# Attention groups of 48 visits, per-group loads from DRAM, and a node layer whose front runs a group further ahead

### Which function is being tuned?

```python
# layer 0: msg = x[src] * norm; agg = segment_sum(msg, dst); two matrices with gelu
# layer 1
e = relu(sum(concat([Z[src, etype], Z[dst, etype]]) * aw[etype]))
m = segment_max(e, dst)
ex = exp(e - m[dst])
h_out = segment_sum((ex / segment_sum(ex, dst)[dst]) * Z[src, etype], dst)
# layer 2: rst = (1 + eps) * x + segment_sum(x[src], dst); two matrices with relu
# layer 3, four heads
logits = leaky_relu(w_k[src] + w_q[dst] + w_e)   # w_e from edge_attr (206250 x 64)
ex = exp(logits - segment_max(logits, dst)[dst])
out = segment_sum(hn[src] * (ex / segment_sum(ex, dst)[dst]), dst) + bias + x
# after each layer: x = layernorm(x + layer(x))
```

### What does the change do?

`attend` takes groups of 48 visits (34 groups and a last one of 28), with a one-hot buffer that holds a whole group (48) instead of a ring of 16. The masks, the rows of target scores and the edge scores of a group, which lay in SBUF or were gathered by GpSimd in each group, are loaded per group by the sync engine's queue from DRAM, two groups ahead; the masks are stored there once, beside layer 0. The columns of indices for group g+1 wait for the multiplied rows of group g-1 to be made, and no longer for its sums. The edge scores are worked out beside layer 2 instead of layer 0, are gathered in visit order by 13 indirect DMAs in layer 2's `node_layer`, and are stored there as `we_v`. In `node_layer` the input, its transposition and the hidden rows of a group are started one group earlier.

```diff
-EARLY = 2
+S = 48
+GS = -(-VU // S)
...
+        we_v = dram("we_v", (V, P * H))
+        mneg_d = dram("mneg_d", (2, V, P), BF16)
+        cont_d = dram("cont_d", (GS * S,))
+        rel_d = dram("rel_d", (GS * S,))
...
+        def empty_spreads(tsb):
+
+            zero = tsb("zero", [P, V])
+            blank = sem("zero_blank")
+            zeroed = sem("zeroed")
+            flat_out = sem("flat_out")
+
+            def sync(sp):
+                sp.wait_ge(blank, 1)
+                for table, cols in ((spread1, R), (spread3, H)):
+                    rows = table[0:VP, :].rearrange("(p j) r -> p (j r)", p=P)
+                    for n in range(cols):
+                        sp.dma_start(rows[:, n * V:(n + 1) * V], zero[:]).then_inc(zeroed, 16)
+                for way, mneg in enumerate((mneg_f, mneg_b)):
+                    sp.dma_start(mneg_d[way].rearrange("(g q) c -> q g c", q=P), mneg[:]).then_inc(zeroed, 16)
+                for flat, first in ((cont_d, cont), (rel_d, rel_first)):
+                    sp.dma_start(flat[0:V].rearrange("(g q) -> q g", q=P), first[:], allow_slow_non_contiguous=True).then_inc(flat_out, 16)
+                sp.wait_ge(flat_out, 32)
+                for flat, row in ((cont_d, cont_s), (rel_d, rel_s)):
+                    sp.dma_start(row[:], flat.rearrange("(g q) -> q g", q=S)[0:1, :], allow_slow_non_contiguous=True).then_inc(zeroed, 16)
+                sp.wait_ge(zeroed, 16 * (R + H + 4))
+
+            def vector(dve):
+                nc.vector.memset(zero[:], 0.0).then_inc(blank, 1)
+
+            return sync, vector
...
-                for table, cols in ((spread1, R), (spread3, H)):
-                    rows = table[0:VP, :].rearrange("(p j) r -> p (j r)", p=P)
-                    for n in range(cols):
-                        sp.dma_start(rows[:, n * V:(n + 1) * V], zero[:]).then_inc(zeroed, 16)
...
-        def attend(tag, table, idx_tl, row, width, score_at, heads, target, curve, before_first, result_out, own_row=None, edge_scores=None):
+        def attend(tag, table, idx_tl, row, width, score_at, heads, curve, before_first, result_out, own_row=None, edge_scores=False):
...
-            LAST = (0, P // 2), (P // 2, 3 * P // 4), (3 * P // 4, VU - (G - 1) * P)
+            PIECES_OF = S // PIECE
+            LAST = VU - (GS - 1) * S
             with ExitStack() as st:
                 tsb, tps = fresh(nc, st)
-                rows = tsb(f"rows_{tag}", [P, 2, P, width])
-                idx_c = tsb(f"idx_c_{tag}", [P, 2, P], I32)
-                neg_c = tsb(f"neg_c_{tag}", [P, 2, P])
-                hot = tsb(f"hot_{tag}", [P, RING, P])
+                rows = tsb(f"rows_{tag}", [P, 2, S, width])
+                idx_c = tsb(f"idx_c_{tag}", [P, 2, S], I32)
+                neg_c = tsb(f"neg_c_{tag}", [P, 2, S])
+                mneg_c = tsb(f"mneg_c_{tag}", [S, 2, 2, P], BF16)
+                target_c = tsb(f"target_c_{tag}", [S, 2, heads, P])
+                hot = tsb(f"hot_{tag}", [P, S, P])
...
-                    body(0, 0, 0, True)
-                    with engine.Fori(0, G // 2 - 1) as j:
-                        body(1 + 2 * j, 1, j, False)
-                        body(2 + 2 * j, 0, j + 1, False)
-                    body(G - 2, 1, G // 2 - 1, False)
-                    for n, (q0, q1) in enumerate(LAST):
-                        body(G - 1, 0, G // 2, False, G - 1 + n, q0, q1)
+                    body(0, 0, 0, True, S)
+                    with engine.Fori(0, GS // 2 - 1) as j:
+                        body(1 + 2 * j, 1, j, False, S)
+                        body(2 + 2 * j, 0, j + 1, False, S)
+                    body(GS - 2, 1, GS // 2 - 1, False, S)
+                    body(GS - 1, 0, GS // 2, False, LAST)
...
+                        def columns(g, u, n):
+                            nc.scalar.copy(idx_c[:, u, 0:n], idx_tl[:, bass.ds(g * S, n)]).then_inc(chunk_ready, 1)
+                            nc.scalar.copy(neg_c[:, u, 0:n], neg_tl[:, bass.ds(g * S, n)]).then_inc(chunk_ready, 1)
+
+                        def body(g, u, uses, first, n):
+                            if first:
+                                columns(0, 0, S)
+                                columns(1, 1, S)
+                            elif n == S:
+                                act.wait_ge(msg_ready, PIECES_OF * g)
+                                columns(g + 1, 1 - u, LAST if isinstance(g, int) and g == GS - 2 else S)
+                            act.wait_ge(chunk_ready, 2 * (g + 1))
+                            for k in range(0, n, QUAD):
+                                if not first:
+                                    act.wait_ge(summed, 1 + (g - 1) * (S // QUAD) + k // QUAD + 1)
+                                one_hots(act, neg_c[:, u, k:k + QUAD], dist, hot, k, dist_ready, g * (S // QUAD) + k // QUAD, hot_ready)
...
-                        def body(g, u, uses, first, turn=None, q0=0, q1=P):
-                            if q0 > 0:
-                                for k in range(q0, q1):
-                                    pool.indirect_dma_start(rows[:, u, k, 0:row], None, table,
-                                                            bass.IndirectOffsetOnAxis(idx_c[:, u, k:k + 1], 0)).then_inc(gathered_last[q0], 16)
-                                return
-                            want = held(pool, COLUMNS * (g + 1))
+                        def body(g, u, uses, first, n):
+                            want = held(pool, 2 * (g + 1))
                             pool.wait_ge(one, 1)
                             pool.wait_ge(chunk_ready, want)
-                            if edge_scores is not None:
-                                pool.indirect_dma_start(edge_c[:, u], None, edge_scores.rearrange("(t x) -> t x", x=P * heads),
-                                                        bass.IndirectOffsetOnAxis(tile_c[:, u], 0)).then_inc(edge_in[u], 16)
-                            for k in range(q0, q1):
+                            for k in range(n):
...
+                        def body(g, u, uses, first, n):
+                            if not (isinstance(g, int) and g < 2):
+                                sp.wait_ge(diff_ready, g - 1)
+                            for way in range(2):
+                                sp.dma_start(mneg_c[0:n, u, way], mneg_d[way, bass.ds(g * S, n), :]).then_inc(group_in[u], 16)
+                            sp.dma_start(target_c[0:n, u], target_d[0:heads, bass.ds(g * (S * P), n * P)].rearrange("h (q c) -> q h c", c=P))\
+                                .then_inc(group_in[u], 16)
+                            if edge_scores:
+                                sp.dma_start(edge_c[0:n, u], we_v[bass.ds(g * S, n), :]).then_inc(group_in[u], 16)
+
+                        body(0, 0, 0, True, S)
+                        body(1, 1, 0, False, S)
+                        with sp.Fori(1, GS // 2) as j:
+                            body(2 * j, 0, j, False, S)
+                            body(2 * j + 1, 1, j, False, S)
+                        body(GS - 1, 0, GS // 2, False, LAST)
...
+                            pe.wait_ge(gathered[u], 16 * S * uses + 16 * n)
+                            pe.nop(nofuse=True)
                             for h in range(heads):
-                                last = nc.tensor.transpose(work[0:q1, h * P:(h + 1) * P], rows[:, u, 0:q1, score_at + h], ident[:])
+                                last = nc.tensor.transpose(work[0:n, h * P:(h + 1) * P], rows[:, u, 0:n, score_at + h], ident[:])
...
+                if edge_rows:
+                    edge_s = tsb(f"edge_s_{tag}", [P, G, P * H])
+                    edge_in = sem(f"edge_in_{tag}")
+                    edge_out = sem(f"edge_out_{tag}")
...
+                        if edge_rows:
+                            sp.wait_ge(edge_in, 16 * G)
+                            sp.dma_start(we_v.rearrange("(g q) x -> q g x", q=P), edge_s[:]).then_inc(edge_out, 16)
...
+                        if edge_rows:
+                            for g in range(G):
+                                pool.indirect_dma_start(edge_s[:, g], None, we_d.rearrange("(t x) -> t x", x=P * H),
+                                                        bass.IndirectOffsetOnAxis(tile_of[:, g:g + 1], 0)).then_inc(edge_in, 16)
...
-                            if not last:
-
-                                inputs(h[:, 0:BPB], g + 1).then_inc(h_ready, 1)
-                                turn(g + 1)
...
+                            if exists(g + 2):
+                                turn(g + 2)
...
+                        def body(g, first):
                             dve.wait_ge(tx_done, g + 1)
                             nc.vector.tensor_copy(x_t[:], t_ps[:, 0:PAIRS * P]).then_inc(xt_ready, 1)
+                            if exists(g + 3):
+                                inputs(h[:, 0:BPB], g + 3).then_inc(h_ready, 1)
+                            if exists(g + 1):
```

(152 more changed lines are left out.)

240 lines of the change are left out of this document (87 added, 153 removed).

### Where does the old version spend its time?

The page is one execution under the profiler, slowest core; times in us unless marked ns, Lnnn a source line. Parts: engine busy times, 40 slices in busy tenths (PEclk is TensorE's granted clock), DMA queues, the critical chain, the costliest instruction groups (busy, mean ns, idle before and its releaser), DMA issues. The chain is left out here.

```text
span 9156.7 us, 87520 instructions
## 1 busy us (share of the span) xinstructions
PE 3876.9 (42%) x18625; PEld 3688.0 (40%) x18626; DVE 1260.9 (14%) x2488; ACT 3395.8 (37%) x9220; POOL 6448.7 (70%) x6784
## 2 busy tenths in 40 slices
PE   6466656565522342423433333333340433424335
PEld 6465656555422332423433333333340433424324
DVE  7100000000330100101110000000022111112113
ACT  1344343434423342533434343433430433424325
POOL 1677777777577777777747777777756777777774
PEclk7555555555655555555555555555555555555555
DMA  2322222222221111111111111111113111111111
GB/s 59 92 56 56 52 56 52 54 56 55 90 49 27 27 27 26 27 27 27 27 25 26 26 26 26 26 26 26 26 21 73 31 31 31 31 30 32 31 31 24
DMA packets 313469, 353.06 MB, mean 39 GB/s; under 512 B 155647, under 2 KB 188517, under 8 KB 309835
## 3 DMA queue, kind: packets, MB, share of 16 engines
q0 software_dynamic: 217552, 231.94, 14.7%
q1 hardware_dynamic: 95664, 117.96, 4.0%
HBM read 309.69 MB, written 42.24 MB: 38 GB/s over the span
## 5 line engine op out<-in xcount | busy, mean ns | idle before, releaser
L775 POOL DMA_INDIRECT rows_l<-table,idx_c_l x3320 | 3132.4, 943 | 1295.9 <-issue 1011.2
L981 POOL DMA_INDIRECT rows_a<-table,idx_c_a x3200 | 3055.4, 955 | 1048.0 <-issue 1048.0
L568 PE MATMUL acc_l<-rows_l,hot_l 128*128 128x65 f32 x6640 | 1491.9, 415 | 1895.1 <-DMA rows_l<-table,idx_c_l 1884.8
L568 PEld LDWEIGHTS acc_l<-rows_l,hot_l 128*128 128x128 f32 x6640 | 1464.0, 332 | 1930.3 <-issue 1930.3
L568 PE MATMUL acc_a<-msg_a,hot_a 128*128 128x66 f32 (+1 forms) x6640 | 1463.4, 422 | 383.9 <-DVE msg_a L1090 243.0
L568 PEld LDWEIGHTS acc_a<-msg_a,hot_a 128*128 128x128 f32 x6640 | 1429.8, 332 | 422.1 <-issue 422.1
L702 ACT ACTIVATE dist_a<-iota,neg_c_a 128x128 bf16<-128x128 f32 x3320 | 1049.8, 387 | 308.8 <-PE acc_a L568 308.8
L702 ACT ACTIVATE dist_l<-iota,neg_c_l 128x128 bf16<-128x128 f32 x3320 | 1049.4, 386 | 32.7 <-PE acc_l L568 27.3
L736 ACT COPY idx_c_l<-src_tl 128x16 int32 (+1 forms) x208 | 42.3, 204 | 2413.0 <-PE acc_l L568 2389.1
L1151 PE MATMUL work_a<-ident,rows_a 128*128 128x128 f32 (+3 forms) x75 | 23.8, 441 | 2018.1 <-DMA rows_a<-table,idx_c_a 2018.1
L931 ACT ACTIVATE score_a<-score_a 128x128 f32<-128x128 f32 (+1 forms) x30 | 14.1, 469 | 2230.1 <-DVE score_a L1059 2230.1
(11 more groups left out here) (254 smaller groups left out, 2164.7 us busy)
## 6 DMA issues: line engine op xcount, KB each, us to landing
rows_l<-table,idx_c_l POOLq DMA_INDIRECT x3320, 2.5
rows_a<-table,idx_c_a POOLq DMA_INDIRECT x3320, 2.5
feat<-edge_attr SPq DMA_DIRECT2D x25, 1125.0 KB
feat<-edge_attr SPq DMA_DIRECT2D x25, 937.5 KB
table<-stage SPq DMA_DIRECT2D x49, 260.0 KB, 2.1
spread<-zero SPq DMA_DIRECT2D x12, 832.0 KB, 14.2
starts_l<-spread SPq DMA_DIRECT2D x2, 3328.0 KB, 11.5
target<-target_d SPq DMA_DIRECT2D x5, 832.0 KB, 9.1
```

The source lines that it names most:

```text
L568: return nc.tensor.matmul(acc[:, bass.ds(at, row.shape[-1])], hot, row, start=False, stop=True, skip_group_check=True)
L775: pool.indirect_dma_start(rows[:, s, k, 0:D], None, table, bass.IndirectOffsetOnAxis(idx_c[:, s, k:k + 1], 0))\
L981: pool.indirect_dma_start(rows[:, u, k, 0:row], None, table, bass.IndirectOffsetOnAxis(idx_c[:, u, k:k + 1], 0)).then_inc(gathered[u], 16)
```

### What were the times without the change?

| | before |
|---|---|
| median time | 9161.08 us |
| profiled execution, its own time | 9158.47 us |
| span of the profiled execution | 9156.7 us |
| GpSimd (POOL) busy | 6448.7 us, 70% |
| TensorE (PE) busy | 3876.9 us, 42% |
| ScalarE (ACT) busy | 3395.8 us, 37% |
| VectorE (DVE) busy | 1260.9 us, 14% |
| gathers of `gather_sum` | 3320, busy 3132.4 us, mean 943 ns, idle just before them 1295.9 us |
| gathers of `attend` (128-visit groups and the first cut) | 3200, busy 3055.4 us, mean 955 ns, idle just before them 1048.0 us |
| DMA | 353.06 MB, mean 39 GB/s |

### Did it help?

New time over old: 0.9856, so faster.

The kernel takes 9031.06 us (median of six runs, 9030.09 to 9032.81) against 9162.97 us for the kernel before (six runs, 9158.54 to 9166.47). The ratio is 0.9856 with a 95% interval of 0.9843 to 0.9869, a gain of 131.9 us or 1.4%.

A forecast was written before the change was run, and what follows sets the result against it. GpSimd's issue of gathers was taken to bound the kernel. 9161 - 70 - 16 - 45 - 15 + 15 + 8 gave about 9038 us, put at 9045 because the pauses may stay in part; range 8985 to 9125 us.

The forecast's parts named there:

- GpSimd's pauses: In the attentions, 3.21 us instead of 0.30 about every 128 gathers, blamed on the 256-gather loop body; 24 gone: -70 us.
- The 13 gathers of edge scores: They leave the attention, -16 us; in the node layer they run before its first scatter.
- The ends: Last gather to closing part in layers 1 and 3: 31 and 38 us expected instead of 45.5 and 69, -45 us.
- The deeper front of the node layers: In the node layers, the deeper front should give about -15 us.
- The move of the edge scores' arithmetic from layer 0 to layer 2: The slowing of neighbouring gathers (1.316 us each in layer 0) moves to layer 2, 0 us.
- More chains beside the gathers: In each attention, 35 maximum chains instead of 15 slow neighbouring gathers, +15 us.
- The shorter lead: 96 gathers of lead instead of 256 end about when layer 1's target rows do, +8 us.
- The strongest way to a slower kernel: Each group boundary stalls GpSimd: 3 us for 44 more, pauses kept, ends gaining nothing, about 9270 us; slower: chance 0.08.

### Why was the prediction right, and where its reasons were not?

The forecast was 9045 us with a range of 8985 to 9125, and faster with a chance of 0.87; 9031.1 us were measured, 131.9 us less than before.

**The main cause is GpSimd's pauses.** The kernel is bound by GpSimd's issue of 6640 gathers, 1.248 us each. In the attentions of the kernel before, each full group of 128 gathers counted on one semaphore, and in front of the 114th GpSimd stood still for 3.3 us instead of 0.3: 24 times, 73 us. Groups of 48 never get that far on one semaphore. In the kernel before, with nothing changed but a second semaphore from the 65th gather of a group on, all 24 pauses vanished and the time fell by 72.6 us (9162.7 to 9090.1), 55% of the whole gain, with groups of 128, their buffers, their loops and the code that was fetched untouched. With the second semaphore from the 121st gather on, all 24 stayed and the time was 9159.3 us (one run).

**The forecast of that term, -70 us, had the size right and the reason wrong.** It took the pauses for a cost of the long unrolled body of 256 gathers. The kernel after with 384 gathers in GpSimd's loop body took 9033.9 us and had none, and layers 0 and 2 with 256 per pass had none. The forecast had compared two loops that differed in length and also in the gathers per semaphore (16 and 128), and named the first. The 13th group of the trace before, 124 gathers in a row on three semaphores and without a pause, could have told the two apart. That the term came out is luck: the new groups are shorter in both ways at once. A shorter loop with 128 gathers on a semaphore, as good by the stated reason, should by these runs have kept the pauses.

**The 13 gathers of edge scores** were forecast to give 16 us by leaving layer 3's attention and to cost nothing in the node layer, where they run before its first scatter. Both held for GpSimd's own time: the attention has 13 gathers of 1.25 us less, 16.2 us, and in the node layer they end 12.6 us before the first scatter, for which GpSimd then waits.

**The ends**, forecast at -45 us, brought 29: 7.4 in layer 1 and 21.6 in layer 3. This term was too large. I had forecast 31 and 38 us from the last gather to the closing part; it was 38.2 and 47.0. Layer 3 by the chain of waits of the kernel after (start, us, what):

```profile
8970.16 7.09 PE acc_a L579 x32
...
8978.21 0.69 DVE score_a L1072
...
8996.48 1.37 issue
8997.85 12.23 PE acc_a L579 x56
```

The last group's rows were asked for by 8964, but the group before it was summed only at 8977.3, because its own chain began at 8932.5; then came 18 us of chain and 13.6 us of multiplication and sums. So the wait for one earlier group is still there, where the kernel before had three cut pieces waiting in a row.

**The deeper front of the node layers**, forecast at -15 us, is worth 22 us: with the old order and all else as in the kernel after, 9056.2 us against 9033.9 for the kernel after with GpSimd's longer loop, which is as fast as the one after. In layer 2's node layer a group of seven blocks takes about 10.3 us instead of 13.7, and the stage 132.9 instead of 153.1; layer 0's took 144.7 instead of 149.4.

**The move of the edge scores' arithmetic from layer 0 to layer 2** was forecast at 0, and for the gathers beside it that is so: those of layer 0 took 2070.9 us with that work beside them and 2072.5 us without. I had read their cost wrongly: the 1.316 us a gather came from a stretch that began at 160 us, and the first gather is at 272. But the term left out the node layers. The last of that arithmetic now runs behind layer 2's last gather and holds up its node layer by 4.1 us, and no longer behind layer 0's. With the order of the node layers put back, layer 2's took 153.1 us against 145.9 before the change, and layer 0's 149.4 against 145.4, together 11 us more. This is why the deeper front shows only as 13.0 and 0.7 us in the two stages of the kernel after. How much of the 11 us the move costs and how much the 13 gathers and the store of the scores, no run separates.

Layer 0's node layer did start its first scatter 3.7 us sooner than before the change, and lost that again in its groups. The granted clock of TensorE, as a mean (0.50 is the lower of its two levels, 1.2 GHz, and 1.00 the upper, 2.4 GHz), was 0.80 in the 85 us of its groups before, with TensorE busy 67 of them, and 0.66 in the same stretch after, with TensorE busy 75. In the three profiled kernels that work out the edge scores beside layer 0 it was 0.75 to 0.80, and in the five that do not, one of them with the old order, 0.64 to 0.70. In the last 65 us of layer 0's gathers TensorE had been busy 41 us in the kernel before and 25 in the one after. That the clock was granted less for this reason is not shown.

**More chains beside the gathers**, forecast at +15 us, cost 11: gathers of over 0.97 us add 24.2 us in layer 1's attention (22.7 before) and 23.9 in layer 3's (14.2 before; 17 of the 24 fall beside the chains' operations on whole score rows, and 7 of the 14). Most of the 24 us of layer 1 falls beside the scans of target rows, as before the change; kernel after, timeline of GpSimd and then of VectorE:

```profile
2505.18 1.87 POOL L988 DMA_INDIRECT rows_a<-table,idx_c_a  x1 [0.30 <-issue]
```
```profile
2504.35 1.95 DVE L1542 TENSOR_TENSOR_SCAN starts_l<-inside,first_l,starts_l 128x832 f32<-128x832 bf16 x1
```

A gather takes 1.87 us there and not 0.94. The Trainium skill, page "SBUF — State Buffer", section "SBUF: two separate sides", says that VectorE in a two-port mode keeps GpSimd from writing the descriptors of its DMAs. The direction agrees with these rows; that the scans run in such a mode no run here shows.

**The shorter lead**, forecast at +8 us, cost nothing: with 96 gathers ahead instead of 256 GpSimd never waited for a buffer. VectorE began to multiply layer 1's first rows at 2611.6 us, and the index columns of the third group stood ready 11.5 us before GpSimd needed them. In layer 3 that margin was 3.6 us, so the lead is only just long enough there.

**The strongest way to a slower kernel**, a stall at each of the 35 boundaries, did not come. (Its 9270 us leave out the 15 us of the chains; with them it is 9285.) From the fifth group on, a group's index columns, which wait for the multiplication that frees its buffer, stood ready 26 to 28 us before GpSimd came to them.

Terms by what was measured: pauses -73, scores' gathers -16, ends -29, deeper front -25 in the trace, the node layers' other cost +11, chains +11, gathers of layers 0 and 2 +3, and about +4 that is put down to nothing: -113 in the profiled spans. That the sum of the forecast came so near is in part luck too: the ends gave 16 us less and the node layers cost 11 us that were in no term, while the deeper front and the chains came out 14 us better and the cost of the shorter lead, 8 us, did not arise. The other 18 us of the timed 132 lie in the profiled executions themselves: that of after was 14.0 us above its median, that of before 4.5 below its own. The profiled execution of the kernel with the long loop took 9034.5 us; against it, the one of after lost 3.7 us in layer 0's node layer and 3.2 in layer 3's attention, and no single place holds the difference.

### What carries over to other kernels?

A loop of indirect DMAs that bounds a kernel should be looked at gather by gather, by its longest waits and where in the sequence they stand: a mean of 1.270 us against 1.248 hid a pause of 3 us at one fixed gather. Where GpSimd issues more than a hundred gathers in a row that count on one semaphore (the pause came at the 114th here), look for such a pause and try a second semaphore; here that is three changed places and 0.8% of the time, against a rewritten attention. Before a difference between two loops is put down to their length, list everything else that differs, and look for a stretch of the same trace that has one without the other.

### What did the runs show of the hardware that was not expected?

- GpSimd paused 3.2 to 3.6 us in front of the 114th of 128 indirect DMAs on one semaphore, in each full group, whether the group began with another DMA on another semaphore (layer 3) or not (layer 1). Runs of 120 and 128 have the pause; runs of 16, 28, 32, 48 and 64 do not. The profile shows nothing that GpSimd waits for in it ("issue"). What GpSimd does in it stays open, and so does whether the limit is on gathers in a row or on gathers between two of TensorE's waits: alternating two semaphores gather by gather was not tried.
- A GpSimd loop body of 384 gathers cost no more than one of 96 (9033.9 us, of 9027.3 to 9035.6, and 9031.1 us), although one instruction queue carried 70 packets instead of 35.
- The arithmetic of the edge scores (TensorE busy 1230 us instead of 736 in the stretch) ran beside a stream of gathers without slowing it: in the kernel after 1660 gathers took 2072.6 us with it (layer 2) and 2072.5 without (layer 0).
